# Relative values in four array tiles of 32 columns, picked once per eight steps

### What does this kernel compute?

```python
rel_k = relative_k[rel_pos]
rel_v = relative_v[rel_pos]
scores = jnp.einsum('bhld,bhrd->bhlr', Q, K) * scale
scores = scores + jnp.einsum('bhld,lrd->bhlr', Q, rel_k)
attn = jax.nn.softmax(scores, axis=-1)
out = jnp.einsum('bhlr,bhrd->bhld', attn, V)
out = out + jnp.einsum('bhlr,lrd->bhld', attn, rel_v)
```

### What was edited?

Each tile of the array takes two rows in place of four: weights of 32 columns and 32 streamed columns, in four tiles of 32 columns side by side. A round of a 128-row chunk is still eight rows. A partition then holds at most two candidates for each group, and with `pick_mask` (the two places that belong to the partition, whatever its tile) one VectorE operation keeps them. It does so once per eight steps for half of `ps_rel`. The kept values lie by group and place, without regard to the tile, so the fold has a weight for each tile, which takes that tile's partitions alone, and is made once per block of 16 steps. The second place for the products in `ps_s`, used at the end of the stage, is gone.

```diff
--- before.py
+++ after.py
@@ -53,7 +53,7 @@
 
 READ_AFTER = 4
 
-TILE = 4
+TILE = 2
 TILES = P // (TILE * DK)
 GROUP = TILES * TILE
 NG = P // GROUP
@@ -127,7 +127,8 @@
     def __init__(self, nc, ctx):
         sb = lambda name, shape, dt=F32: ctx.enter_context(nc.sbuf_tensor(name, shape, dt))
         self.group_mask = sb("group_mask", [P, TILES, TILE])
-        self.fold = sb("fold", [P, VPAD])
+        self.pick_mask = sb("pick_mask", [P, TILE])
+        self.fold = sb("fold", [P, TILES, VPAD])
 
         self.table = sb("table", [P, EXT], F32R)
 
@@ -290,7 +291,11 @@
                 dve.wait_ge(ident_ready, 1)
                 nc.vector.memset(shared.fold[:], 0.0).then_inc(fold_ready, 1)
                 dve.wait_ge(fold_ready, 1)
-                nc.vector.tensor_reduce(shared.fold[:, 0:DK], identity[:].rearrange("p (k d) -> p d k", d=DK), AX.X, ALU.add).then_inc(fold_ready, 1)
+                for a in range(TILES):
+                    nc.vector.tensor_reduce(shared.fold[:, a, 0:DK],
+                                            identity[:, a * TILE * DK:(a + 1) * TILE * DK].rearrange("p (v d) -> p d v", d=DK), AX.X, ALU.add)
+                dve.wait_ge(mask_made, 3)
+                nc.vector.tensor_reduce(shared.pick_mask[:], shared.group_mask[:].rearrange("p a i -> p i a"), AX.X, ALU.add)
 
             normalize(0)
             rest_of_weights()
@@ -456,22 +461,22 @@
         sem = lambda name: ctx.enter_context(nc.semaphore("a_" + name))
 
         o_sb, identity, offs, bias, q_st, k_st = kept.o_sb, kept.identity, kept.offs, kept.bias, turned.q_st, turned.k_st
-        group_mask, fold, table, rel_w, last_v, values = (shared.group_mask, shared.fold, shared.table, shared.rel_w, shared.last_v,
-                                                          shared.values)
+        pick_mask, fold, table, rel_w, last_v, values = (shared.pick_mask, shared.fold, shared.table, shared.rel_w, shared.last_v,
+                                                         shared.values)
         carrier = sb("carrier", [P, 2])
         low = sb("low", [P, BIAS_SLOTS])
         warm = sb("warm", [P, 1])
         sums = sb("sums", [P, LBS, H])
         rinv = sb("rinv", [P, 2, H])
         probs_t = sb("probs_t", [P, 2, NT, H, P])
-        picked = sb("picked", [P, 2, H, 2, 4 * GROUP])
+        picked = sb("picked", [P, 2, H, NG, TILE])
 
         out_t = sb("out_t", [P, 2, 4 * P])
 
         ps_r = ps("r", [P, 2, S])
         ps_s = ps("s", [P, S])
         ps_t = ps("t", [P, 2, S])
-        ps_rel = ps("rel", [P, 2, 4, H, TILE])
+        ps_rel = ps("rel", [P, NG, H, TILE])
         ps_out = ps("out", [P, 2, S])
 
         q_loaded = shared.q_loaded
@@ -508,16 +513,6 @@
 
 
             return not (first and i < 0) and not (last and i >= 0)
-
-        def alternates(m, last):
-
-
-            return last and m >= -3
-
-        def rel_at(m, last):
-            if alternates(m, last) and m % 2:
-                return ps_s[:].rearrange("p (a g h i) -> p a g h i", a=2, g=4, h=H)[:, m % 2]
-            return ps_rel[:, m % 2]
 
         def row_half(h):
 
@@ -675,23 +670,21 @@
                         nc.vector.tensor_tensor(o_sb[:, lb % 2].rearrange("p (h d) -> p h d", h=H),
                                                 ps_t[:, n % 2].rearrange("p (h d) -> p h d", h=H)[:, :, 0:DK],
                                                 rinv[:, lb % 2].unsqueeze(2).to_broadcast([P, H, DK]), ALU.mult).then_inc(o_ready, 1)
-                    if w % 4 == 3 and there(w, first, last):
-
-                        m = w // 4
-                        dve.wait_ge(rel_psum, STEPS * b + 4 * (m + 1))
-                        need(dve, rel_folded, 2 * LBS * b + m // 2 - 1, 2 * LBS * least + m // 2 - 1)
-                        for a in range(TILES):
-                            ins = nc.vector.tensor_tensor(
-                                picked[:, m // 2 % 2, :, m % 2].rearrange("p h (g a i) -> p a g h i", a=TILES, i=TILE)[:, a], rel_at(m, last),
-                                group_mask[:, a].unsqueeze(1).unsqueeze(1).to_broadcast([P, 4, H, TILE]), ALU.mult)
-                        ins.then_inc(rel_picked, 1)
+                    if w % (NG // 2) == NG // 2 - 1 and there(w, first, last):
+
+                        lb, m = w // NG, w // (NG // 2)
+                        half = slice(m % 2 * NG // 2, (m % 2 + 1) * NG // 2)
+                        dve.wait_ge(rel_psum, STEPS * b + NG // 2 * (m + 1))
+                        need(dve, rel_folded, LBS * b + lb - 1, LBS * least + lb - 1)
+                        nc.vector.tensor_tensor(picked[:, lb % 2, :, half].rearrange("p h g i -> p g h i"), ps_rel[:, half],
+                                                pick_mask[:].unsqueeze(1).unsqueeze(1).to_broadcast([P, NG // 2, H, TILE]), ALU.mult).then_inc(rel_picked, 1)
 
             passes(dve, body)
 
         @block.scalar
         def _(act):
 
-            nc.scalar.activation(warm[:], fold[:, 0:1], ACT.Exp)
+            nc.scalar.activation(warm[:], fold[:, 0, 0:1], ACT.Exp)
 
             def body(b, first, last, least):
                 for slot in range(STEPS):
@@ -731,7 +724,7 @@
                     pair = w // (2 * H) - 1
                     if w % (2 * H) == 0 and there(pair, first, last):
 
-                        act.wait_ge(rel_folded, 2 * LBS * b + 4 * (pair + 1))
+                        act.wait_ge(rel_folded, LBS * b + 2 * (pair + 1))
                         need(act, o_psum, LBS * b + 2 * pair, LBS * least + 2 * pair)
                         nc.scalar.activation(out_t[:], ps_out[:], ACT.Copy).then_inc(out_copied, 1)
 
@@ -739,15 +732,17 @@
 
         @block.tensor
         def _(pe):
-            def fold_rows(b, m):
-
-                x, part = m // 2 % 2, m % 2
-                pe.wait_ge(rel_picked, 4 * LBS * b + 2 * (m + 1))
-                for k in range(2):
-                    for j in range(4):
-                        out = ps_out[32 * j:32 * j + 32, k].rearrange("p (q x l) -> p q x l", q=2, x=2)[:, :, x, 64 * part:64 * part + 64]
-                        src = picked[:, m % 2].rearrange("p (q k j) a l -> p k j q (a l)", k=2, j=4)[:, k, j]
-                        ins = nc.tensor.matmul(out, fold[:], src, start=False, stop=(part == 1), skip_group_check=True, tile_position=(0, 32 * j))
+            def fold_rows(b, lb):
+
+                x = lb % 2
+                pe.wait_ge(rel_picked, 2 * (LBS * b + lb + 1))
+                for a in range(TILES):
+                    for k in range(2):
+                        for j in range(4):
+                            out = ps_out[32 * j:32 * j + 32, k].rearrange("p (q x g a i) -> p x a q g i", q=2, x=2, a=TILES, i=TILE)[:, x, a]
+                            src = picked[:, lb % 2].rearrange("p (q k j) g i -> p k j q g i", k=2, j=4)[:, k, j]
+                            ins = nc.tensor.matmul(out, fold[:, a], src, start=False, stop=(a == TILES - 1), skip_group_check=True,
+                                                   tile_position=(0, 32 * j))
                 ins.then_inc(rel_folded, 1)
 
             def turn_free(b, n, first, last, least):
@@ -801,7 +796,7 @@
                         ins.then_inc(t_psum, 1)
                     pair = w // (2 * H) - 1
                     if w % (2 * H) == 0 and there(pair, first, last):
-                        fold_rows(b, 4 * pair + 3)
+                        fold_rows(b, 2 * pair + 1)
                     if w % (2 * H) in (2, 3) and there(pair, first, last):
 
                         x = w % (2 * H) - 2
@@ -814,7 +809,7 @@
                         ins.then_inc(o_psum, 1)
                     if there(w, first, last):
                         lb, g = w // H, w % H
-                        m = w // 4
+                        m = w // (NG // 2)
                         if w % (2 * H) in VALUES_AT:
 
                             (q, c), pair = VALUES_AT[w % (2 * H)], w // (2 * H)
@@ -839,11 +834,8 @@
 
                         if g == 0:
                             pe.wait_ge(t_copied, STEPS * b + H * (lb + 1))
-                        if g % 4 == 0:
-                            if alternates(m, last) and not alternates(m - 1, last):
-                                pe.wait_ge(s_added, B * STEPS)
-                            before = m - 2 if alternates(m, last) else m - 1
-                            need(pe, rel_picked, 4 * LBS * b + before + 1, 4 * LBS * least + before + 1)
+                        if w % (NG // 2) == 0:
+                            need(pe, rel_picked, 2 * LBS * b + m, 2 * LBS * least + m)
                         chunks = [c for c in range(NT) if not past_table(lb, c)]
                         for c in chunks:
                             for a in range(TILES):
@@ -853,12 +845,12 @@
                                 assert u >= U_LOW
                                 at = U_HIGH - (u + TILE - 1)
                                 rows = slice(a * TILE * DK, (a + 1) * TILE * DK)
```

(6 more changed lines are left out.)

### What did one profiled run look like?

The page is one execution under the profiler, slowest core; times in us unless marked ns, Lnnn a source line. Parts: engine busy times, 40 slices in busy tenths (PEclk is TensorE's granted clock), DMA queues, the critical chain, the costliest instruction groups (busy, mean ns, idle before and its releaser), DMA issues. The chain is left out here.

```text
span 473.7 us, 11277 instructions; the slowest of 8 cores (460.1 to 473.7 us)
## 1 busy us (share of the span) xinstructions
PE 407.7 (86%) x4287; PEld 281.6 (59%) x4287; DVE 304.9 (64%) x778; ACT 261.0 (55%) x565; POOL 128.4 (27%) x186
## 2 busy tenths in 40 slices
PE   1294487978999996999999999999976969889897
PEld 1283143545666764666666666766665935476797
DVE  2573054766667774667786766887211899987782
ACT  3132575876767764777887767863005224654740
POOL 3000122132222222222232321330004824562440
PEclk9998555599999997999999999999985989999999
DMA  7998899899999989999899998893872000000002
GB/s 184 261 332 289 241 273 300 277 304 325 290 291 315 305 253 301 281 247 312 268 303 319 314 293 270 283 315 108 254 239 68 0 1 0 1 2 1 0 1 89
DMA packets 49702, 100.77 MB, mean 213 GB/s; under 512 B 7472, under 2 KB 19888, under 8 KB 49392
## 3 DMA queue, kind: packets, MB, share of 16 engines
q1 hardware_dynamic: 39632, 67.80, 42.4%
q0 software_dynamic: 10016, 32.25, 25.4%
HBM read 53.89 MB, written 45.88 MB: 211 GB/s over the span
## 5 line engine op out<-in xcount | busy, mean ns | idle before, releaser
L630 POOL DMA_DIRECT2D bias<-offset_scratch x128 | 68.8, 538 | 245.3 <-DMA offset_scratch<-offs 214.0
L653 DVE CUSTOM_DVE_ANT_0 bias<-ap_s,bias 128x512 f32<-128x512 f32 x128 | 87.9, 687 | 69.8 <-issue 61.9
L729 ACT ACTIVATE bias<-bias,a_low 128x512 f32<-128x512 f32 x128 | 92.4, 722 | 23.5 <-DVE a_low L653 22.8
L780 PE MATMUL ap_r<-table,q_st 64*128 64x320 f32 (+2 forms) x192 | 72.3, 429 | 25.4 <-DMA q_st<-q_scratch 10.7
L800 PE MATMUL ap_t<-identity,bias 128*128 128x128 f32 x512 | 91.7, 306 | 0.4 <-DVE a_probs_t L665 0.4
L665 DVE COPY a_probs_t<-ap_t 128x512 f32<-128x512 f32 x128 | 88.2, 689 | 5.7 <-PE ap_t L800 5.6
L856 PEld LDWEIGHTS ap_rel<-a_probs_t,rel_w 128*64 128x64 f32 x1792 | 62.4, 138 | 33.7 <-issue 31.1
L856 PE MATMUL ap_rel<-a_probs_t,rel_w 128*64 128x64 f32 x1792 | 78.5, 230 | 0.4 <-DVE a_picked L684 0.4
L800 PEld LDWEIGHTS ap_t<-identity,bias 128*128 128x128 f32 x512 | 58.6, 150 | 31.3 <-issue 22.6
L791 PE MATMUL ap_s<-k_st,q_st 64*128 64x512 f32 x128 | 69.1, 540 | 1.9 <-DVE a_low L653 1.9
L714 ACT ACTIVATE offs<-ap_r 128x640 f32<-128x640 f32 x64 | 45.0, 703 | 36.7 <-PE ap_r L780 27.6
(11 more groups left out here) (143 smaller groups left out, 550.1 us busy)
## 6 DMA issues: line engine op xcount, KB each, us to landing
offset_scratch<-offs SPq DMA_DIRECT2D x96, 320.0 KB, 5.7
bias<-offset_scratch POOLq DMA_DIRECT2D x96, 256.0 KB, 5.8
offset_scratch<-offs SPq DMA_DIRECT2D x32, 256.0 KB, 6.0
bias<-offset_scratch POOLq DMA_DIRECT2D x32, 192.0 KB, 6.3
rel_w<-in_table_v SPq DMA_DIRECT2D x8, 640.0 KB, 13.4
q_st<-q_scratch SPq DMA_DIRECT2D x32, 128.0 KB, 6.9
k_st<-k_scratch SPq DMA_DIRECT2D x32, 128.0 KB, 6.1
probs_t<-in_w SPq DMA_DIRECT2D x2, 1024.0 KB, 12.1
```

Source lines behind the costliest of these rows:

```text
L630: pool.dma_start(bias[:, (STEPS * b + load) % BIAS_SLOTS, 0:moved(load // H)], bass.AP(offset_dram.tensor, offset_dram.offset + i * P * RW ...
L653: nc.vector.tensor_tensor_reduce(out=bias[:, place], in0=ps_s[:], in1=bias[:, place], scale=1.0, scalar=NEG, op0=ALU.add, op1=ALU.min, acc ...
L729: nc.scalar.activation(bias[:, place], bias[:, place], ACT.Exp, bias=low[:, place:place + 1], scale=-1.0, accum_out=sums[:, lb, h:h + 1]). ...
L780: return nc.tensor.matmul(ps_r[:, part, 0:n], q_rows(r), table[row_half(h), at + part * n:at + (part + 1) * n], start=True, stop=True)
```

### How fast was the old version?

| | busy us | share of the span | instructions |
|---|---|---|---|
| TensorE matmuls | 407.7 | 86% | 4287 |
| TensorE weight loads | 281.6 | 59% | 4287 |
| VectorE | 304.9 | 64% | 778 |
| ScalarE | 261.0 | 55% | 565 |
| GpSimd | 128.4 | 27% | 186 |

### What was expected?

TensorE was taken to set the pace, with DMA close behind at 0.92; of its 26 us net saving, 6 us steady plus 3 us tail less 1 us, 8 us, were counted, giving 468 us, range 457 to 488 us.

### Faster or slower?

Change in run time: +2.2%.

The kernel became slower: 488.4 us, the median of four runs (484.85 to 489.69), beside 475.78 us before (474.51 to 477.49). The ratio is 1.0225, with a 95% interval of 1.0167 to 1.0284. The profiled execution took 484.85 us. In some executions, whatever the kernel, the cores of one die show a lower clock than the others and take some per cent longer, so ratios are of executions without that, and where a profiled execution has it the cores of the other die are read.

The account below looks back on a forecast made before the run.

Parts of the forecast that it names:

- What the tiles save on TensorE: Relative matmuls: rounds of four at 54 ns, 29 ns less each, save 28 us; net of the fold, about 26 us.
- The fold: Fold of a row block: 16 rounds of 83 ns in place of eight of 142 ns, 1.5 us more over eight blocks.
- The picks: VectorE's picks fall from 64 operations of 419 ns to 16, 20 us less; off the path, so counted as nothing.
- the lost second place: In the tail, TensorE now waits for picks, as the products' second place is gone: 1 us lost.
- How much of it reaches the end: Of TensorE's 26 us, 6 us gained in the steady part and 3 us in the tail, less 1 us: 8 us.
- The DMA share of 0.92: DMA engines close behind TensorE where the change acts, leaving a few per cent, so most of the 26 us can't reach the end.
- Steady part: Steady part of attention: 6 us of TensorE's saving was counted as reaching the end.
- Tail: End of attention: 3 us gained, less 1 us for picks that it now waits for.
- The rival in the prediction: Relative matmuls: issue cost of 25 ns each, 16 us more in all, ending at 492 us; slower by over 0.5% had 0.26.

### Why was the prediction wrong?

The prediction was 468 us, faster; measured were 488.4 us, slower. Below, the steady part is the part of attention from the first relative matmul to the last transposition of probabilities, and the tail is what follows up to the last relative matmul. Half clock is time at the lower level of 1.2 GHz. Unless said otherwise, figures are means of the eight cores.

- **What the tiles save on TensorE (28 us for the relative matmuls, less 1.5 us for the fold)**: right in the sum, but not in its parts. With the traffic of the offsets cut down in both kernels, the steady part was 28 us shorter with the new tiles (197.5 against 225.5 us), and the whole kernel 20 us faster. Counted from each matmul's start to the next one's, without idle time, the relative matmuls gave 20 us of the 28 (65.0 to 45.1 us), and 2 us more in the tail. The fold became cheaper by 1.7 us, not dearer. The rest, 6 us, came from the matmuls of the values beside them (33.9 to 27.5 us), which the prediction didn't count; why they got shorter isn't shown. At full clock a round of four short matmuls took 54 ns in the steps with 32 of them, as estimated. But a round of two long ones took 77 ns in most steps (16 in 0.62 us), and 83 ns only in those with 12.
- **The picks**: right. They are 16 operations of 423 ns, and TensorE waited for them 0.7 us before relative matmuls in the tail of the slowest core, within the 1 us put down for the lost second place.
- **How much of it reaches the end (8 us: 6 in the steady part, 3 in the tail, less 1)**: this is the step that failed. The DMA share of 0.92 was read as a cap on the gain: data would come no faster. That TensorE's own instructions could come late was put at nothing. They travel over the same engines, in packets of 16,384 bytes, and each holds 256 of them: 85 of the 93 holes described next begin at the same place modulo 256 in TensorE's count of instructions. The change doubles the relative matmuls and shortens them, so that a packet's worth is used up in 5.4 us instead of about 9, and in the tail faster still. When a packet comes late, TensorE runs dry and stands for 0.5 to 5.3 us, and behind most of these holes its clock is at half for a few us.
- **Steady part**: the saving of 28 us became a loss of 1.3 us (233.7 to 235.0 us). TensorE's idle time grew by 16.1 us (5.1 to 21.2 us), of which 13.3 us are holes behind instruction packets (0.2 to 13.5 us) and 2.8 us other idle time. Its time without the idle time fell by only 15 us (228.6 to 213.8 us), where with light traffic it fell by 28 us (225.2 to 197.0 us). These 13 us go with the half clock, which rose from 6.7 to 29.5 us: work done in those 23 us more would have taken half as long at full clock, 11 us.
- **Tail**: 9.4 us longer (17.1 to 26.5 us) instead of 2 us shorter, with 11.5 us of such holes instead of 0.8 us, and 11.9 us at half clock instead of 0.4 us.
- **The rival in the prediction**, a cost of 25 ns for each matmul's issue, named 492 us and came near by accident: each took 13 to 14 ns. The Trainium skill, "TensorEngine Tiling (Array Packing)", section "Instruction Overhead", gives about 60 cycles of overhead to each matmul and advises against tiles taken from a dimension that is already small. In matmuls that go round four tiles this trace doesn't show such a cost: 14 ns are 34 cycles of 2.4 GHz.

The main cause of the measured outcome is TensorE running out of instructions because their packets come late beside the data traffic: 25.0 us of holes a core instead of 1.0 us, and the lower clock behind them. Two experiments show it from both sides. With the offsets' traffic cut in both kernels and every TensorE instruction kept, the steady part had no such hole, and the new tiles won by 20 us. With only the next stage's loads held back, the tail went from 26.5 to 17.6 us. The number of instructions alone doesn't do it: the old tiles with 1920 tiny matmuls added had 42 packets between the first and the last relative matmul, as against 44 in the changed kernel, and 1 to 3 us of holes, at a slower pace of 7.1 us a packet.

Not settled: how the time of a late packet divides between waiting behind other transfers and its own way. With no other transfer under way, 3.8 us of holes stayed in the tail. The light traffic also took away nearly all waits for data (0.3 and 0.5 us of idle time were left in the steady part), so it isn't shown how much of the 28 us would reach the end at full traffic if only the packets came in time.

### What carries over to other kernels?

Splitting matmuls over more tiles saves array time but spends instructions. Look at how long TensorE takes for 256 instructions, and at the DMA share in that stretch: 9 us a packet was safe here at a share of 0.9, 5.4 us was not, 7.1 us at 0.75 to 0.86 nearly was, and 5 us was safe at 0.30 to 0.56. Holes ended by "issue", of a few us, at the same place modulo 256, are missing instructions; large loads for the next stage, started where TensorE has nothing but short matmuls left, are the first to look at. Holding them back until attention's end shortened the tail by 9 us but the stage behind it took 18 us longer, so they would have to be spread or moved ahead, which no run here tried.

### What did the runs show of the hardware?

- Rounds of four tiles with 32 weight columns and 32 streamed ones run at 13 to 14 ns a matmul; before, rounds of two with 64 ran at 38 to 42 ns, and both carry float32 in two instructions.
- When a packet is late, TensorE stops at one fixed record modulo 256 (187, in 85 of 93 holes of the changed kernel), and goes on 1.3 to 1.5 us after the packet's end in most cases; the packet itself takes about 1 us in the median.
- A hole costs more than itself: behind the four in the tail of the slowest core, 2.4 to 3.8 us long, the granted clock was 0.52 to 0.62 in the stretches of 3 to 4 us that follow. With half of the relative matmuls left out, TensorE had 9 us of such holes and waited for ScalarE and VectorE instead, and the clock was at half for as long (44 us a core) as in the changed kernel (41 us).
- A tiny matmul isn't free between long ones in the same tiles: 1920 of a single bf16 column lengthened the time from the first to the last relative matmul by 50 us, 26 ns each.
